# Preparing the constant rows of the score stack: GpSimd memsets and queue copies, or ScalarE fills

**Profile.** The page is one execution under the profiler, slowest core; times in us unless marked ns, Lnnn a source line. Parts: engine busy times, 40 slices in busy tenths (PEclk is TensorE's granted clock), DMA queues, the critical chain, the costliest instruction groups (busy, mean ns, idle before and its releaser), DMA issues. The chain is left out here.

```text
span 167.1 us, 3540 instructions; the slowest of 8 cores (161.5 to 167.1 us)
## 1 busy us (share of the span) xinstructions
PE 154.1 (92%) x1304; PEld 119.8 (72%) x1304; DVE 101.4 (61%) x243; ACT 69.8 (42%) x127; POOL 42.4 (25%) x57
## 2 busy tenths in 40 slices
PE   7969999935999999989999999999999987889995
PEld 5749788723876866868676768788678866668774
DVE  4162658912483378990789986828774791366452
ACT  0932324104314270258736547743984054424210
POOL 8854563000050000024100326003423334021001
PEclk9999999995555699999999999999999999999999
DMA  2854877755951000157000010000040000100101
GB/s 67 244 140 113 313 189 176 246 169 163 334 191 64 4 4 4 46 213 226 4 8 4 19 49 4 3 1 6 0 129 0 0 0 0 65 4 2 63 4 63
DMA packets 11657, 13.92 MB, mean 83 GB/s; under 512 B 2223, under 2 KB 8495, under 8 KB 11605
## 3 DMA queue, kind: packets, MB, share of 16 engines
q1 hardware_dynamic: 11639, 13.69, 26.6%
HBM read 5.69 MB, written 1.05 MB: 40 GB/s over the span
## 5 line engine op out<-in xcount | busy, mean ns | idle before, releaser
L1027 DVE TENSOR_REDUCE row_max<-ps_wide 128x4 f32<-128x1024 f32 (+1 forms) x24 | 28.7, 1217 | 12.9 <-PE ps_wide L601 12.9
L588 PE MATMUL ps_wide<-stack 64*128 64x128 f32 (+1 forms) x256 | 29.6, 334 | 5.0 <-DMA stack<-shift_turned 4.9
L588 PEld LDWEIGHTS ps_wide<-stack 64*128 64x128 f32 x256 | 20.2, 208 | 13.2 <-issue 9.8
L806 ACT ACTIVATE p<-ps_wide 128x1024 f32<-128x1024 f32 x24 | 24.2, 1027 | 10.0 <-PE ps_wide L601 9.8
L1207 POOL TENSOR_TENSOR rstd<-var,neg_half 128x2 f32<-128x2 f32 x12 | 8.5, 705 | 75.2 <-DVE var L1084 75.2
L740 PE MATMUL ps_m<-idle 128*128 128x256 bf16 x144 | 20.6, 301 | 3.3 <-DVE bq_fold L977 1.6
L740 PEld LDWEIGHTS ps_m<-idle 128*128 128x128 bf16 x144 | 14.7, 106 | 7.6 <-DVE bq_fold L977 1.9
L897 POOL TENSOR_TENSOR xT_lo<-x_in,xT_hi 128x512 fp32r<-128x512 f32 x4 | 5.5, 1382 | 26.8 <-ACT xT_hi L762 26.8
L641 PE MATMUL ps_o<-p,v_pad 128*32 128x256 f32 (+1 forms) x256 | 12.1, 329 | 0.0
L1176 POOL MEMSET stack<- 128x4096 f32 x3 | 10.5, 3513 | 0.3 <-POOLq L1283 0.3
L870 ACT ACTIVATE x<-sum,neg_mr,rstd 128x256 f32<-128x256 f32 x8 | 4.4, 593 | 13.4 <-POOL neg_mr L1213 13.4
(11 more groups left out here) (140 smaller groups left out, 298.8 us busy)
## 6 DMA issues: line engine op xcount, KB each, us to landing
stack<-parts SPq DMA_DIRECT2D x24, 256.0 KB, 2.9
x_in<-in_x_turned SPq DMA_DIRECT2D x4, 256.0 KB, 5.5
x_res<-in_x SPq DMA_DIRECT2D x4, 256.0 KB, 2.8
out_x<-sum SPq DMA_DIRECT2D x8, 128.0 KB, 1.8
p<-in_weights SPq DMA_DIRECT2D x3, 256.0 KB, 6.0
w_whole<-in_weights SPq DMA_DIRECT2D x1, 768.0 KB, 9.6
p<-in_weights SPq DMA_DIRECT2D x1, 512.0 KB, 6.9
w_whole<-in_weights SPq DMA_DIRECT2D x1, 512.0 KB, 5.8
```

Of the source, the lines that this page charges most:

```text
L588: nc.tensor.matmul(target[:, at_h:at_h + width], stack[slot_of(n)][r0:r0 + STACK_ROWS, left, h // 2, rows_at:rows_at + P], stack[slot_of(n ...
L806: nc.scalar.activation(p[:, c, :], wide_of("T", n, c)[:], ACT.Exp).then_inc(exp_done[c], 1)
L1027: nc.vector.tensor_reduce(row_max[:, half, :, j0:j0 + nj, tile], wide_of("S", n, c)[:].rearrange("p (g j w) -> p g j w", j=nj, g=2), AX_X, ...
```

**Starting point.**

| | before |
|---|---|
| time, median of 3 runs | 169.05 us (168.6 to 169.28) |
| profiled execution: its time / its span | 168.9 us / 167.1 us |
| spans of the 8 cores | 161.5 to 167.1 us |
| mean granted TensorE clock of the 8 cores | 0.928 to 0.968 |
| TensorE busy | 154.1 us (92%) |
| VectorE / ScalarE / GpSimd busy | 101.4 / 69.8 / 42.4 us |
| moved by DMA | 13.92 MB |

**Computes.**

```python
q = split_heads(x @ Wq.T + bq)
k = split_heads(x @ Wk.T + bk)
q_lr = einsum('bhtd,hdr->bhtr', q, Wq_lsr)
k_lr = einsum('bhtd,hdr->bhtr', k, Wk_lsr)
scores = einsum('bhir,bhjr->bhij', q_lr, k_lr) / sqrt(32)
scores = where(causal_mask, -inf, scores)
y = einsum('bhij,bhjd->bhid', softmax(scores), v) @ Wo.T + bo
x = layernorm(x + y)
# then cross-attention and feed-forward, each with residual and layernorm
```

**Modification.** VectorE clears a 128 x 512 pattern tile, the queue loads the five constant rows into it twice (once for each head group), and ScalarE writes each of the three stack slots whole, in two copies that repeat the pattern over the 8 head pairs. The memsets of the slots by GpSimd, the rounding of the edge rows on ScalarE, and the six copies of the rows from slot 2 to the slots by the queue are gone. The order lists of all five engines are written anew.

```diff
 SP_ORDER
-    square0 lsr0 edges0 cols0 wq0 x0 wk0 wx0 small0 wo0 rows0 wv0 x1 spread0 spread0.1 spread0.2 spread0.3 x2 rows2
-    wf0 spread1 rows1 ctx2 spread1.2 spread1.1 ctx1 shift0 spread1.3 whole0 x3 ctx0 spread2 spread2.1 res0 spread2.2
...
+    lsr0 cols0 wq0 edges0 square0 x0 x1 small0 wk0 wo0 wv0 wx0 spread0 spread0.2 spread0.1 spread0.3 ctx0 x2 x3 wf0
+    spread1 spread1.1 spread1.2 shift0 spread1.3 spread2 spread2.2 spread2.1 spread2.3 whole0 shift0.1 clear3 ctx3
...
 ACT_ORDER
-    edgesr0 xhi0 qhi0 qhi0.1 khi0 khi0.1 xhi1 qhi1 xhi2 khi1 vpad0 vpad1 qhi2 khi2 exp0 vpad2 xhi3 kxc0 exp0.2 exp0.3
...
+    fill0 xhi0 fill0.1 qhi0 qhi0.1 khi0 khi0.1 xhi1 fill1 fill1.1 qhi1 fill2 khi1 xhi2 vpad0 fill2.1 vpad1 xhi3 qhi2
...
 POOL_ORDER
-    blank2 blank0 xlo0 consts0 xlo1 blank1 xlo2 xlo3 resc0 dev0 resc1 xp0 dev0.1 dev1 xp1 resc2 dev1.1 dev2 dev0.2
...
+    consts0 xlo0 xlo1 xlo2 xlo3 resc0 dev0 resc1 xp0 dev0.1 dev1 resc2 xp1 dev1.1 dev2 xp2 dev0.2 resc3 dev2.1 dev3
...
-                    sp.wait_ge(blanked[n], 1)
-                if n == RING - 1:
-                    for r in range(RING):
-                        sp.wait_ge(rows_loaded[r], 16 * 2)
+                    sp.wait_ge(prepared[n], 2)
...
             def load_edges():
-                sp.dma_start(edge_raw[:], edges).then_inc(loaded["loaded_edges"], 16)
-
-            def edge_rows(n, part):
-                sp.wait_ge(blanked[n], 1)
-                sp.wait_ge(edges_rounded, 2)
+
+                sp.wait_ge(pattern_blank, 1)
                 for g in range(2):
                     r0 = 64 * g + EDGE_ROW
-                    sp.dma_start(stack[n][r0:64 * g + STACK_ROWS:KINDS].bitcast(F32).rearrange("p s j t -> p (s j t)"),
-                                 edges_at.bitcast(F32).rearrange("p s j t -> p (s j t)")).then_inc(rows_loaded[n], 16)
+                    sp.dma_start(pattern[r0:64 * g + STACK_ROWS:KINDS], edges).then_inc(loaded["loaded_edges"], 16)
...
-            def edgesr(n, part):
-
-                act.wait_ge(loaded["loaded_edges"], 16)
-                act.wait_ge(blanked[RING - 1], 1)
-                for s in range(2):
-                    nc.scalar.copy(edges_at[:, s], edge_raw[:, s:s + 1].to_broadcast([EDGE_ROWS, PAIRS, T])) \
-                        .then_inc(edges_rounded, 1)
+            def fill(n, s):
+
+                act.wait_ge(loaded["loaded_edges"], 32)
+                nc.scalar.copy(stack[n][:, s], pattern[:, s:s + 1].to_broadcast([P, PAIRS, T])).then_inc(prepared[n], 1)
...
+            def clean(n, part):
+
+                nc.vector.memset(pattern[:], 0.0).then_inc(pattern_blank, 1)
...
-            def blank(n, part):
-
-                nc.gpsimd.memset(stack[n][:].bitcast(F32).rearrange("p s j t -> p (s j t)"), 0.0).then_inc(blanked[n], 1)
```

More of the change, by code:

```diff
@@ L33 @@
 SP_ORDER = """
-    square0 lsr0 edges0 cols0 wq0 x0 wk0 wx0 small0 wo0 rows0 wv0 x1 spread0 spread0.1 spread0.2 spread0.3 x2 rows2
-    wf0 spread1 rows1 ctx2 spread1.2 spread1.1 ctx1 shift0 spread1.3 whole0 x3 ctx0 spread2 spread2.1 res0 spread2.2
-    shift0.1 spread2.3 shift1 spread3 spread3.1 shift1.1 spread3.3 res1 spread3.2 ctx3 clear3 shift2 shift2.1 res2
-    shift3 shift3.1 store0 store0.1 res3 store1 store1.1 store2.1 store2 store3 store3.1
+    lsr0 cols0 wq0 edges0 square0 x0 x1 small0 wk0 wo0 wv0 wx0 spread0 spread0.2 spread0.1 spread0.3 ctx0 x2 x3 wf0
@@ L38 @@
+    spread1 spread1.1 spread1.2 shift0 spread1.3 spread2 spread2.2 spread2.1 spread2.3 whole0 shift0.1 clear3 ctx3
+    shift1 spread3.1 spread3.3 res0 spread3 ctx2 ctx1 spread3.2 res1 shift1.1 shift2 shift2.1 shift3 res2 shift3.1
+    res3 store0 store0.1 store1 store1.1 store2.1 store2 store3 store3.1
 """
 PE_ORDER = """
-    warm22.8 warm21.8 lsr0 warm4.4 bias0 fold0 warm20.8 q0 k0 c0 wx0 q1 k1 S0.2 S0 v0 S0.3 S0.4 v1 turn0 S0.5 S0.1 q2
-    k2 T0 S1.3 v2 S1 S1.2 turn0.1 kx0 T0.2 pb0 T0.3 S1.1 k3 S1.4 T0.5 PV0 turn1 T0.4 T0.1 vx0 S1.5 S2.2 PV0.1 S2.1 S2
@@ L42 @@
[L42 to L46, removed]
@@ L47 @@
-    warm3.4
+    warm22.8 warm21.8 lsr0 warm20.8 bias0 fold0 warm4.4 q0 k0 c0 wx0 q1 k1 S0.2 S0 v0 S0.3 S0.4 v1 turn0 S0.5 S0.1 q2
+    k2 T0 S1.3 v2 T0.2 S1 turn0.1 S1.2 k3 S1.1 T0.3 kx0 S1.4 T0.5 PV0 turn1 T0.4 T0.1 pb0 S1.5 PV0.1 S2.2 S2 vx0 q3
+    S2.1 T1.3 z0 v3 S2.3 S2.5 turn1.1 vx1 kx1 T1 xt0 T1.2 T1.5 sc0 T1.4 S2.4 turn2 PV1 T1.1 S3.1 g0 S3 S3.3 turn2.1
+    PV1.1 T2.2 T2.3 zz0 T2.5 S3.4 z1 T2 S3.5 vx2 kx2 xx0 S3.2 T2.1 PV2 turn3 T2.4 xt1 kf0 sc1 T3.2 PV2.1 turn3.1 T3.3
+    T3 g1 rf0 zz1 vf0 z2 T3.1 kx3 xx1 T3.4 T3.5 PV3 xt2 vx3 sc2 PV3.1 kf1 g2 rf1 zz2 vf1 z3 warm24.8 warm15.4 xx2
@@ L48 @@
+    warm11.4 warm23.8 warm0.4 xt3 warm5.4 sc3 kf2 rf2 g3 warm14.4 zz3 vf2 warm26.8 warm27.8 warm10.4 warm25.8 xx3
+    warm12.4 warm17.4 warm7.4 warm1.4 kf3 rf3 vf3 warm6.4 warm9.4 warm19.4 warm16.4 warm18.4 warm3.4 warm13.4 warm2.4
+    warm8.4
 """
 ACT_ORDER = """
-    edgesr0 xhi0 qhi0 qhi0.1 khi0 khi0.1 xhi1 qhi1 xhi2 khi1 vpad0 vpad1 qhi2 khi2 exp0 vpad2 xhi3 kxc0 exp0.2 exp0.3
-    khi3 exp0.5 exp0.4 exp0.1 vxc0 qhi3 exp1.3 vxc1 norm0 xtc0 vpad3 exp1 exp1.2 aexp0 kxc1 exp1.5 anrm0 exp1.4 exp1.1
@@ L52 @@
-    gc0 exp2.2 exp2.3 exp2.5 norm0.1 exp2 norm1 xxc0 kxc2 xtc1 exp2.4 vxc2 exp2.1 relu0 ksq0 aexp1 anrm1 exp3.3 gc1
-    exp3 tanh0 norm1.1 exp3.5 exp3.2 kxc3 xxc1 norm2 exp3.1 xtc2 vxc3 exp3.4 aexp2 anrm2 relu1 gc2 ksq1 tanh1 norm2.1
-    xxc2 norm3 xtc3 aexp3 anrm3 relu2 gc3 tanh2 ksq2 norm3.1 xxc3 relu3 ksq3 tanh3
+    fill0 xhi0 fill0.1 qhi0 qhi0.1 khi0 khi0.1 xhi1 fill1 fill1.1 qhi1 fill2 khi1 xhi2 vpad0 fill2.1 vpad1 xhi3 qhi2
+    exp0 khi2 vpad2 exp0.2 khi3 exp0.3 exp0.5 kxc0 exp0.4 exp0.1 vxc0 qhi3 exp1.3 vpad3 vxc1 norm0 kxc1 exp1 xtc0
@@ L55 @@
+    exp1.2 exp1.5 aexp0 exp1.4 anrm0 exp1.1 gc0 exp2.2 exp2.3 exp2.5 norm0.1 exp2 vxc2 xxc0 norm1 kxc2 exp2.4 xtc1
+    exp2.1 relu0 aexp1 exp3.2 ksq0 anrm1 gc1 tanh0 exp3.3 exp3 norm1.1 exp3.1 kxc3 xxc1 norm2 exp3.4 xtc2 exp3.5 vxc3
+    aexp2 anrm2 relu1 ksq1 gc2 tanh1 norm2.1 xxc2 norm3 xtc3 aexp3 anrm3 relu2 tanh2 gc3 ksq2 norm3.1 xxc3 relu3 ksq3
+    tanh3
 """
 DVE_ORDER = """
-    still0 zero0 lsrc0 folded0 biasc0 weight0.1 qlo0 bvrep0 klo0 qlo0.1 weight0.2 cc0 klo0.1 wxc0 qlo1 max0.2 max0
@@ L58 @@
[L58 to L62, removed]
@@ L63 @@
-    stat2 delta3 mixk3 fin2 fin2.1 mixr3 gate3 sum3 stat3 fin3 fin3.1
+    still0 zero0 clean0 lsrc0 biasc0 folded0 bvrep0 weight0.1 qlo0 qlo0.1 klo0 weight0.2 cc0 klo0.1 wxc0 qlo1 max0.2
+    max0 klo1 max0.3 neg0 max0.4 turnc0 max0.5 max0.1 neg0.1 qlo2 max1.3 klo2 turnc0.1 max1 wvf0 max1.2 max1.1 klo3
+    neg1 max1.4 turnc1 out0 pbc0 max1.5 out0.1 max2.2 max2 neg1.1 qlo3 max2.1 res0 max2.3 turnc1.1 neg2 max2.5 smax0
+    turnc2 max2.4 neg2.1 srec0 out1 max3.1 max3 turnc2.1 max3.3 out1.1 ress0 max3.4 res1 max3.5 max3.2 delta0 neg3
@@ L64 @@
+    neg3.1 turnc3 mixk0 mixr0 out2 smax1 srec1 out2.1 turnc3.1 ress1 gate0 sum0 res2 stat0 delta1 mixk1 mixr1 out3
+    smax2 srec2 fin0.1 fin0 out3.1 ress2 gate1 sum1 res3 stat1 delta2 mixk2 smax3 mixr2 fin1.1 srec3 fin1 ress3 gate2
+    sum2 stat2 delta3 mixk3 fin2 mixr3 fin2.1 gate3 sum3 stat3 fin3 fin3.1
 """
 POOL_ORDER = """
-    blank2 blank0 xlo0 consts0 xlo1 blank1 xlo2 xlo3 resc0 dev0 resc1 xp0 dev0.1 dev1 xp1 resc2 dev1.1 dev2 dev0.2
-    resc3 xp2 dev2.1 dev3 xp3 dev1.2 dev3.1 dev2.2 dev3.2
+    consts0 xlo0 xlo1 xlo2 xlo3 resc0 dev0 resc1 xp0 dev0.1 dev1 resc2 xp1 dev1.1 dev2 xp2 dev0.2 resc3 dev2.1 dev3
@@ L68 @@
+    dev1.2 xp3 dev3.1 dev2.2 dev3.2
 """
@@ L169, in decoder_layer @@
         stack = [sb(f"stack{r}", [P, 2, PAIRS, T], F32R) for r in range(RING)]
-        edges_at = stack[RING - 1][0:EDGE_ROWS]
         row_max = sb("row_max", [P, 2, 2, PAIRS // 2, NT])
@@ L198, in decoder_layer @@
         sum3 = sb("sum3", [P, NT, C])
-        edge_raw = sum3[0:EDGE_ROWS]
+        pattern = sum3
         x1, x1p, x3 = sum1, sum1, sum3
@@ L271, in decoder_layer @@
         stack_loaded = [[sem(f"stack_loaded{s}_{r}") for r in range(RING)] for s in range(2)]
-        edges_rounded = sem("edges_rounded")
+        pattern_blank = sem("pattern_blank")
         shift_cleared = sem("shift_cleared")
-        blanked = [sem(f"blanked{r}") for r in range(RING)]
+        prepared = [sem(f"prepared{r}") for r in range(RING)]
         shift_loaded = [[sem(f"shift_loaded{r}_{half}") for half in range(2)] for r in range(RING)]
-        rows_loaded = [sem(f"rows_loaded{r}") for r in range(RING)]
         ctx_loaded = [sem(f"ctx_loaded{r}") for r in range(B)]
@@ L423, in _ @@
                       "x": lambda n, part: load_x(n), "spread": spread,
-                      "edges": lambda n, part: load_edges(), "shift": load_shift, "rows": edge_rows, "clear": clear_shift, "res": lambda n, part: load_res(n),
+                      "edges": lambda n, part: load_edges(), "shift": load_shift, "clear": clear_shift, "res": lambda n, part: load_res(n),
                       "ctx": lambda n, part: load_ctx(n), "store": store}
@@ L608, in S @@
```

(10 more changed lines are left out.)

**After the run.** The kernel now needs 4.9% less time.

The kernel after took 160.88 us (median of 4 runs, 160.35 to 162.34), the kernel before 169.03 us (168.6 to 169.28): ratio 0.951, 95% interval 0.941 to 0.961. The profiled execution after took 161.25 us, with a span of 159.5 us on its slowest core (core 1; the eight spans are 153.5 to 159.5 us).

A forecast was written before the change was run, and what follows sets the result against it. The prediction took TensorE to bound the kernel in its first third, until a 4.87 us stop, and its order to set the pace again after about 58 us. Sum: 169 - 4 - 5 = 160 us, between 155 and 166 us.

The forecast's parts named there:

- The wait for the shift rows, from 4.87 us to about 1 us, is 4 us won.: TensorE's stop before batch 0's shift rows: they land near 34 us, leaving about 1 us of wait, 4 us won.
- The queue was too late because of the copies and their data.: Queue at the shift load: without six 80 KB row copies, 4.6 us of issuing, it should be waiting near 31 us.
- With the pause gone the clock stays up, worth 5 us, as VectorE and the loads will not let more show.: Stretch of 37.5 to 58 us: 18.4 us busy at half clock would take about 9 us; 5 us counted.
- The step that took VectorE for a limit: From 37.5 to 58 us, VectorE's 9 us and the loads keep part of the clock gain hidden; 5 us counted.
- The first loads come up to 3 us later, and removed work ahead of them roughly pays for that.: Kernel start: first loads issued up to 3 us later behind the edge loads, roughly paid for by removed work.
- What is won should reach the end, as TensorE's order sets the pace afterwards.: After about 58 us: TensorE's order sets the pace again, so the gain should reach the end.
- The rival, fills that delay the batch behind them and give 172 us,: ScalarE's fills delay batch 1's key parts; wait grows 2 to 3 us, clock stays low, about 172 us; slower: 0.11.
- the clock's term: Stretch of 37.5 to 58 us: the clock staying up for most of it was counted as 5 us won.
- the two terms: The shift-row wait, 4 us won, and the clock staying up behind it, 5 us won.

**Why the prediction was right in the sum, and where it was not.**

The main cause of the gain is that the six row copies left the queue. Taken out alone from the kernel before, they took TensorE's wait for the shift rows with them on all eight cores, and the kernel took 164.4 us against 169.1 us (ratio 0.980, 0.958 to 1.002, so that in time alone this run just misses being clear of noise); put back alone into the kernel after, they brought a wait of 5.0 to 7.1 us back on all eight cores, and the kernel took 173.7 us instead of 160.9 us (1.037 times the kernel before, 1.014 to 1.061). Of the 8 us that were won, the copies alone account for 4.7 us at the medians, or 3.4 us by the ratio; no run assigns the rest, and the earlier first context load of the new list is only argued for it.

- *The wait for the shift rows, from 4.87 us to about 1 us, is 4 us won.* Right. It is 0 to 0.6 us after, and the first T, the matmuls that need these rows, starts 3.9 us earlier between the slowest cores (35.7 against 39.6 us), 4.6 us on the mean of the eight.
- *The queue was too late because of the copies and their data.* Right, and order alone does not do it: with the shift load merely moved ahead in the old list, its issue stalled 2.5 to 3.4 us, TensorE still waited 1.8 to 4.1 us for it and then 3.4 to 4.6 us for the stack loads behind it, and the kernel took 172.3 us. How little data holds the queue is seen in the kernel before, in the windows ahead of the late issue (core 6; second to last column the share of 16 DMA engines that is busy, last column GB/s):

```profile
32.00:33.00 1.00, 1.00 (x11) 1.00 (x10) 1.00 (x2) 0.00 (x0) 0.00 (x0) 1.00 0.80 264
33.00:34.00 1.00, 1.00 (x10) 1.00 (x10) 0.92 (x4) 0.00 (x0) 0.00 (x0) 1.00 0.27 59
34.00:35.00 1.00, 0.77 (x7) 0.57 (x5) 0.00 (x0) 0.00 (x0) 0.00 (x0) 1.00 0.22 52
35.00:36.00 1.00, 0.00 (x0) 0.00 (x0) 0.00 (x0) 0.00 (x0) 0.00 (x0) 1.00 0.64 235
```

  From 33 to 35 us four of sixteen engines' worth of work (0.27 x 16 = 4.3, 0.22 x 16 = 3.5) goes on, at 52 to 59 GB/s, while the queue stands in the issue of one stack load for 3.2 us (31.1 to 34.3 us) and of the next for 1.2 us. The trace's records of single DMA packets show whose work that is: each copy is five packets of 16 KB, one for each partition that it reads, 30 in all on the queue of every core, and on core 6 one takes 0.6 to 2.5 us, where a stack load's packets of 2 KB take 0.08 us at the median. They make up about 5.7 of the 7.8 engine-microseconds that are busy from 33 to 35 us, and the last of them ends at 36.0 us, just before the shift load is issued. The kernel after and the kernel with the copies taken out have no such packet on this queue. So in this stretch the copies load a few engines deeply while the rest stand idle. The Trainium skill, "DMA: Bandwidth & Descriptors", section "Why a DMA increments its semaphore by 16 and not by 1", says that a transfer from this kind of queue is cut over the largest number of engines up to 16 that divides its slowest dimensions, taken from the lowest-numbered ones. By that page five rows go to the same five engines each time, 16 KB to each of them per copy (an estimate from the page and the 80 KB of the profile). By that rule, the trace's packets of 16 KB and its 3.5 to 4.3 busy engines agree roughly; no record names single engines, so which engines they are is argued. Nor was a copy of the same bytes over more partitions tried: how much of the harm is the few long packets, and how much the 480 KB and the 4.6 us of issuing, stays open.
- *With the pause gone the clock stays up, worth 5 us, as VectorE and the loads will not let more show.* The mechanism was right; on the slowest core the size was too small by about 2 us. From the first T to the first PV (the matmuls that use the first exponentials) the slowest core went from 18.5 to 11.4 us, 7.1 us, and the mean of the eight from 16.2 to 11.0 us, 5.2 us; 0.7 us of either is work moved behind it. The step that took VectorE for a limit missed: it was busy 13.4 of the 16 us from 42 to 58 us and TensorE 15.9 us, at 2.4 GHz. That the low clock follows the idle stretch, and is a cost of its own, was seen by filling the wait of the kernel before with 44 idle matmuls. On four cores the clock then stayed up, and T to PV took 11.2 to 12.1 us there, against 13.7 to 18.5 us before. The time stayed at 169.1 us, as the slowest core sets it and the clock of the other four fell a little later; on three of them TensorE had just waited 1.4 to 1.5 us for the first context load, and why it fell on the fourth stays open.
- *The first loads come up to 3 us later, and removed work ahead of them roughly pays for that.* This step held on the mean of the cores and failed on the slowest. The two edge loads now wait for VectorE's clearing, and the load of the square matrix stands behind them: it is issued at 5.14 us instead of 0.73 us. VectorE's first product needs it and starts at 7.92 us instead of 5.82 us, and TensorE stands still for it 0.6 to 2.1 us, at least 1.4 us on six of the eight cores. In return TensorE's waits of 1.6 us for VectorE on all cores and of 0.5 to 1.9 us for GpSimd on six are gone, and one of 0.7 us is new. On the slowest core the first S, the scores for the row maxima, started at 25.1 us, against 23.5 us on the slowest before; over the eight cores it was 21.9 to 25.1 us after and 23.1 to 23.5 us before, 0.6 us later on the mean. On the six cores with the longer wait the clock from 8 to 25 us was 0.70 to 0.90, and on the two with 0.6 us it was 1.00; before, it was 0.81 to 0.90 on six cores and 1.00 on two.
- *What is won should reach the end, as TensorE's order sets the pace afterwards.* This step failed in part: 11 us were won by the first PV and 7.6 us reached the end. From the first PV to the end every core took 108.9 to 109.4 us before, and 110.2 to 110.5 us after on four cores. That is work and not waiting: on two of these four TensorE was busy 104.9 us in this part, against 103.7 us on two cores before, and idle 5.5 to 5.6 us against 5.2 to 5.7 us. The moved group is 0.7 us of it, and what the rest is stays open. The four other cores took 112.1 to 112.6 us, at a clock of 0.81 in the last part.
- *The rival, fills that delay the batch behind them and give 172 us,* did not come about: six fills took 11.3 us in all, but the second query eviction behind two of them still waited for TensorE, and the queue stood idle 2.6 us for the shift rows.

So luck had a part in a total of 160.9 us against the 160 us forecast. Between the slowest cores two misses nearly cancelled: the clock's term was too small by about 2 us, and 3.5 us were given back behind it that were not foreseen. On the mean of the eight cores the two terms, 4.6 and 5.2 us, were close to the 4 and 5 us forecast, and 2.3 us were given back.

**What to carry to other kernels.**

On one in-order queue, a transfer is to be priced by what it does to the transfers behind it: six small copies of 80 KB each, which TensorE was never seen to wait for, cost 3 to 5 us (taken out of one kernel, with an interval that just reaches no change) to 13 us (put into the other), because a tiny load that TensorE needed stood behind them. If a short load is late, look at how long its issue and those ahead of it last and at the DMA share meanwhile. If issues stretch while the share is low, look for a transfer from few partitions ahead of them and take it out; here, moving the needed load ahead of others did not help, and reshaping the copies was not tried. And count an idle stretch of TensorE twice, once for itself and once for the clock behind it; filling it with idle matmuls did not shorten this kernel, as the clock still fell on four cores, on three of them behind a next load that was late too.

**What the runs showed of the hardware that was not expected.**

In the profiled execution of the kernel after, cores 0, 1, 6 and 7 ran their last stretch at a granted clock of 0.81, between the two usual levels, while the other four stayed at 1.00 from 140 to 150 us. In the profile of the kernel before all eight stayed at 1.00 there. Core 1 after, windows:

```profile
130.00:140.00 10.00, 9.54 (x49) 7.87 (x49) 3.97 (x14) 3.78 (x11) 1.29 (x2) 0.94 0.09 30
140.00:150.00 10.00, 9.85 (x61) 7.95 (x59) 5.35 (x15) 2.91 (x5) 1.81 (x4) 0.81 0.08 26
150.00:159.50 9.50, 7.76 (x47) 5.85 (x46) 3.28 (x10) 0.60 (x1) 0.69 (x1) 0.81 0.09 29
```

It goes with about 2 us more from the first PV to the end (112.1 to 112.6 against 110.2 to 110.5 us). No run here was made to find what sets it off. The Trainium skill, "TensorE: Matmul & The Clock Gate", in Part 1, tells of a peak-current limiter that takes a whole die to 13/16 of its clock when several of its cores run dense matmuls. The level agrees (13/16 = 0.81); the reach does not, since two cores of each die (cores 0 to 3 and 4 to 7) kept 1.00, and here the measurement decides. Whether it is that limiter, no run here shows.

The width of a copy cost ScalarE nothing: 2048 elements per partition took 1.89 us in 5 partitions before and 1.90 us in 128 after, so writing whole slots cost no more per copy than rounding five rows did.
